# A graph network's opening: node statistics in four groups, row numbers and the addition of beta on GpSimd

### What is the reference?

```python
h = relu(layernorm(x))
# layer 0
ei = concat([h[src], edge_attr])
msg = sigmoid(ei @ Wg + bg) * (relu(ei @ W1 + b1) @ W2 + b2)
out = segment_sum(msg, dst) + h
x = x + layernorm(out) * gamma + beta
h = relu(layernorm(x))
# layer 1: projections of the nodes for each type, gathered by edge
fwd = mean over dst of (h @ Wf[type])[src] + forward_bias
bwd = mean over src of (h @ Wb[type])[dst] + backward_bias
x = x + 2 * (h @ Wl) + self_bias + fwd + bwd
```

### What was edited?

The rows of x are loaded, and their statistics taken, in groups of 4, 6, 7 and 8 blocks instead of 10 and 15. Eight weight and bias loads are issued by SyncE instead of ScalarE. ScalarE takes one square root early. GpSimd makes the row numbers (`row_src`, `row_dst`) and adds beta to all 25 blocks in one instruction, after all blocks are normalised and before it waits for the table; before, VectorE did this in two parts, before and behind the edge tiles of layer 0. VectorE's remaining edge preparation is spread in smaller pieces over the blocks.

```diff
-XA = 10
+XG = (0, 4, 10, 17, NB)
@@ sync
-            for c, (b0, b1_) in enumerate(((0, XA), (XA, NB - 1))):
+            for c, (b0, b1_) in enumerate(zip(XG[:-1], XG[1:-1] + (NB - 1,))):
                 sp.dma_start(res[:, b0:b1_, :], x[b0 * P:b1_ * P, :].rearrange("(b p) f -> p b f", p=P)).then_inc(s_x[c], 16)
...
+            for n, w in enumerate((W1, Wg)):
+                for h in range(2):
+                    sp.dma_start(wbraw[h * DE:(h + 1) * DE, n * H:(n + 1) * H], w[H:H + DE, :]).then_inc(s_w, 16)
+            sp.dma_start(w2raw.rearrange("p (k f) -> p k f", k=HK), W2.rearrange("(k p) f -> p k f", p=P)).then_inc(s_w, 16)
+            for d, bias in enumerate((b2, bbias)):
+                sp.dma_start(bias_raw[:, d, :], bias.to_broadcast([2, H])).then_inc(s_w, 16)
+            sp.dma_start(bias_raw2[:, 0, :], b2.to_broadcast([2, H])).then_inc(s_w, 16)
             for b in range(NB):
                 sp.wait_ge(s_tabc, b + 1)
@@ gpsimd
+            pool.wait_ge(s_idx, 48)
+            nc.gpsimd.tensor_copy(src_f[:, :], src_t[:, :])
+            nc.gpsimd.tensor_copy(scr[1], typ_i).then_inc(s_etab, 1)
+            pool.wait_ge(s_etab, 1)
+            nc.gpsimd.tensor_scalar(scr[1], scr[1], float(NPAD), None, ALU.mult).then_inc(s_etab, 1)
+            pool.wait_ge(s_etab, 2)
+            pool.wait_ge(s_eblk, 1)
+            nc.gpsimd.tensor_tensor(src_f[:, :], scr[1], src_f[:, :], ALU.add).then_inc(s_etab, 1)
+            nc.gpsimd.tensor_tensor(key[:, :], scr[1], dst_f[:, :], ALU.add).then_inc(s_etab, 1)
+            pool.wait_ge(s_etab, 4)
+            nc.gpsimd.tensor_copy(row_src[:, :], src_f[:, :])
+            nc.gpsimd.tensor_copy(row_dst[:, :], key[:, :]).then_inc(s_rows, 1)
             reduce_windows(0)
+            pool.wait_ge(s_rows, 1)
+            pool.wait_ge(s_w, 16 * NW)
+            pool.wait_ge(s_h[0], NB)
+            nc.gpsimd.tensor_tensor(res[:, :, :], res[:, :, :], beta_b[:, :].unsqueeze(1).to_broadcast([P, NB, H]),
+                                    ALU.add).then_inc(s_beta, 1)
             for k in range(TS):
                 pool.wait_ge(s_tabst[k], 16 * -(-(NB - k) // TS))
-            pool.wait_ge(s_idx, 48)
             nc.gpsimd.tensor_copy(slot[:, 0:2, :].rearrange("p a j -> p (a j)"), src_t[:, 0:2 * J]).then_inc(s_plan, 1)
@@ scalar
+            act.wait_ge(s_eps, 1)
+            nc.scalar.activation(first_root[:, :], eps_t[:, :], ACT.Sqrt, bias=eps_t[:, 0:1])
...
-            sqrt_var(0, 0, 0, XA)
+            sqrt_var(0, 0, 0, XG[1])
             normalise(0, 0, res, ACT.Relu)
             normalise(0, 1, res, ACT.Relu)
             for b in range(NB):
-                if b == 6:
-                    sqrt_var(0, 1, XA, NB)
+                if b + 3 in XG[1:-1]:
+                    c = XG.index(b + 3)
+                    sqrt_var(0, c, XG[c], XG[c + 1])
@@ vector
+            input_statistics(0)
+            ln_scales(0, 0, 0, XG[1])
...
             for b in range(NB):
                 evacuate_hT(0, b)
                 if b >= 1:
                     store_table(b - 1)
-                if b == 1:
+                if b + 4 in XG[1:-1]:
+                    input_statistics(XG.index(b + 4))
+                elif b + 3 in XG[1:-1]:
+                    c = XG.index(b + 3)
+                    ln_scales(0, c, XG[c], XG[c + 1])
+                elif b == 2:
+                    numbers()
+                elif b == 5:
                     edge_blocks()
-                elif b == 2:
-                    window_extremes(0, scr[0])
-                elif b == 4:
-                    dve.wait_ge(s_x[1], 16)
-                    dve.wait_ge(s_xlast, 16)
-                    ln_statistics(0, res, XA, NB)
-                elif b == 6:
-                    ln_scales(0, 1, XA, NB)
                 elif b == 8:
-                    edge_tables()
-                elif b == 11:
-                    edge_rows()
-                elif b == 14:
+                    edge_numbers()
+                elif b == 10:
+                    block_max(scr[0])
+                elif b == 12:
+                    block_min(0, scr[0])
+                elif b == 17:
                     dve.wait_ge(s_w, 16 * NW)
                     split([wbs[:, c, :] for c in range(2)], wbraw)
...
-            add_beta(0, NB // 2 + 1)
             features_low(0, 0)
...
-            add_beta(NB // 2 + 1, NB)
             messages(ST - 1, 1)
...
+            dve.wait_ge(s_beta, 1)
             for g in range(NB // GB + 1):
                 if g < NB // GB:
                     ln_statistics(1, acc, GB * g, GB * (g + 1))
```

More of the change, by code:

```diff
@@ L82, in gnn_program @@
         ones_c = sb("ones_c", [P, 1])
+        first_root = sb("first_root", [P, 1])
         ws = sb("ws", [P, 2, 2, 2 * H], F32R)
@@ L169, in gnn_program @@
         s_memset = sem("s_memset")
-        s_x = [sem(f"s_xin{k}") for k in range(2)]
+        s_x = [sem(f"s_xin{k}") for k in range(len(XG) - 1)]
         s_wt = sem("s_wt")
@@ L176, in gnn_program @@
         s_idx = sem("s_idx")
+        s_eps = sem("s_eps")
+        s_eblk = sem("s_eblk")
+        s_etab = sem("s_etab")
+        s_rows = sem("s_rows")
+        s_beta = sem("s_beta")
         s_w = sem("s_w")
@@ L457, in normalise @@
             def normalise(k, b, src, func):
-                if k == 0 and b in (0, XA):
-                    act.wait_ge(s_norm[k], 1 + b // XA)
+                if k == 0 and b in XG:
+                    act.wait_ge(s_norm[k], 1 + XG.index(b))
                 elif k == 2 and b % GB == 0:
@@ L880, in window_extremes, with block_max, block_min @@
             def window_extremes(k, blk):
-                v = blk.rearrange("p (s j) -> p s j", j=J)
-                nc.vector.tensor_reduce(wred[:, 0, :], v, AX.X, ALU.max)
-                link(nc.vector.tensor_reduce(wred[:, 1, :], v, AX.X, ALU.min))
+                block_max(blk)
+                block_min(k, blk)
+            def block_max(blk):
+                nc.vector.tensor_reduce(wred[:, 0, :], blk.rearrange("p (s j) -> p s j", j=J), AX.X, ALU.max)
+            def block_min(k, blk):
+                link(nc.vector.tensor_reduce(wred[:, 1, :], blk.rearrange("p (s j) -> p s j", j=J), AX.X, ALU.min))
                 nc.vector.tensor_scalar(wred[:, 1, :], wred[:, 1, :], -1.0, None, ALU.mult).then_inc(s_wmm[k], 1)
@@ L900, in windows @@
                                                op0=ALU.mult, op1=ALU.subtract).then_inc(s_win[k], 1)
+            nc.vector.memset(eps_t[:, :], EPS).then_inc(s_eps, 1)
             nc.vector.memset(res[:, NB - 1, :], 0.0).then_inc(s_xzero, 1)
@@ L904, in _ @@
             link(nc.vector.memset(ones_k[:, :].bitcast(F32), 1.0))
-            nc.vector.memset(eps_t[:, :], EPS)
             link(nc.vector.memset(ones_c[:, :], 1.0))
@@ L927, in _, with numbers @@
             dst_blk, key_i = row_src[:, :], key[:, :].bitcast(I32)
-            def edge_blocks():
+            def numbers():
                 dve.wait_ge(s_memset, 1)
@@ L932, in edge_blocks, with edge_numbers @@
                 link(nc.vector.tensor_copy(iota[:, :], slot_iota))
+            def edge_blocks():
                 dve.wait_ge(s_idx, 48)
                 link(nc.vector.tensor_scalar(dst_blk, dst_i, 7, None, ALU.logical_shift_right))
+            def edge_numbers():
                 nc.vector.tensor_copy(scr[0], dst_blk)
                 link(nc.vector.tensor_copy(dst_f[:, :], dst_i))
[L938 to L945, removed]
+                nc.vector.memset(ones_c[:, :], 1.0).then_inc(s_eblk, 1)
             def edge_keys():
+                dve.wait_ge(s_rows, 1)
                 link(nc.vector.tensor_scalar(key_i, src_t[:, :], 4096, 16, ALU.bitwise_or, ALU.logical_shift_left))
@@ L952, in _, with input_statistics @@
             link(nc.vector.memset(acc[:, :, H:AW], 0.0))
-            dve.wait_ge(s_x[0], 16)
-            ln_statistics(0, res, 0, XA)
-            ln_scales(0, 0, 0, XA)
+            def input_statistics(c):
+                dve.wait_ge(s_x[c], 16)
+                if XG[c + 1] == NB:
+                    dve.wait_ge(s_xlast, 16)
+                ln_statistics(0, res, XG[c], XG[c + 1])
+            input_statistics(0)
+            ln_scales(0, 0, 0, XG[1])
             dve.wait_ge(s_wthi, 1)
@@ L1108, in add_further @@
                     add_block(hi)
-            def add_beta(b0, b1_):
-                part = res[:, b0:b1_, :]
-                link(nc.vector.tensor_tensor(part, part, beta_b[:, :].unsqueeze(1).to_broadcast([P, b1_ - b0, H]), ALU.add))
-            add_beta(0, NB // 2 + 1)
             features_low(0, 0)
```

### What does the profiler show before the change?

How to read it: one execution, slowest core, us unless ns; L and a number is a source line. 1 busy time by engine, 2 the same in 40 slices (tenths; PEclk the granted TensorE clock), 3 DMA queues, 4 the chain that set the end, 5 groups by cost and what they waited for, 6 DMA issues and landing times.

```text
span 3746.5 us, 72813 instructions
## 1 busy us (share of the span) xinstructions
PE 3218.7 (86%) x21136; PEld 2766.2 (74%) x21137; DVE 2458.5 (66%) x3369; ACT 1001.8 (27%) x1563; POOL 2494.5 (67%) x3139
## 2 busy tenths in 40 slices
PE   5999999999999996999877778878867778777776
PEld 4999999999999995787656666656756666665654
DVE  6899999999999998887665663223254444444433
ACT  3455555555555554443111111111120000000000
POOL 1777777777777770001777777777777777777775
PEclk8999999999999998999998999999989999999999
DMA  5666666666666662565555557555543333333333
GB/s 167 171 174 179 171 178 171 177 167 176 173 172 172 170 171 74 197 209 190 164 164 163 166 165 175 167 156 166 165 116 105 105 105 105 105 105 105 105 105 114
DMA packets 322755, 569.99 MB, mean 152 GB/s; under 512 B 73896, under 2 KB 218392, under 8 KB 322584
## 3 DMA queue, kind: packets, MB, share of 16 engines
q0 software_dynamic: 137984, 411.19, 39.6%
q1 hardware_dynamic: 182732, 154.33, 13.0%
q10 hardware_dynamic: 1868, 2.52, 0.2%
HBM read 452.43 MB, written 115.41 MB: 152 GB/s over the span
## 4 chain that ended last, share of the span: by engine, by line
PE 43%; POOL 27%; issue 13%; DVE 11%; DMA 2%; DVEq 1%; ACT 1%; POOLq 0%; ACTq 0%
POOL hr L429 17%; PE pc L679 14%; PE pa L689 9%; PE pu L669 5%; POOL fa L429 4%; PE pg L653 4%; DVE tops L1229 4%; DVE key L1232 4%; PE pu L661 3%; POOL ws L429 2%; POOL rows_b L429 1%; PE pc L641 1%; POOL rows_a L429 1%; PE pu L786 1%; PE pg L786 1%
## 5 line engine op out<-in xcount | busy, mean ns | idle before, releaser
L410 POOL DMA_INDIRECT fa<-ptab,slot x784 | 775.9, 990 | 327.3 <-issue 256.3
L429 POOL DMA_INDIRECT hr<-proj,row_dst x784 | 741.5, 946 | 238.7 <-issue 237.5
L429 POOL DMA_INDIRECT fa<-proj,row_src x400 | 379.4, 949 | 466.5 <-DMA proj<-fa 343.4
L679 PE MATMUL pc<-ws,hr 128*128 128x256 f32 x4704 | 606.5, 285 | 0.0
L679 PEld LDWEIGHTS pc<-ws,hr 128*128 128x128 f32 x4704 | 573.5, 190 | 0.9 <-issue 0.9
L689 PE MATMUL pa<-fa,onehot 128*128 128x256 f32 x904 | 242.7, 418 | 126.5 <-issue 60.5
L689 PEld LDWEIGHTS pa<-fa,onehot 128*128 128x128 f32 x904 | 180.5, 207 | 185.5 <-issue 158.0
L731 PE MATMUL pu<-hr,fa 128*128 128x258 f32 x1056 | 248.0, 387 | 78.2 <-issue 42.4
L1013 DVE SCALAR_TENSOR_TENSOR fa<-pc,base,src_f 128x1024 f32<-128x1024 f32 (+1 forms) x210 | 261.8, 1248 | 74.8 <-issue 63.6
L1046 DVE TENSOR_TENSOR acc<-acc,pa 128x256 f32 x196 | 82.2, 419 | 341.7 <-PE pa L689 339.8
L731 PE MATMUL pg<-hr,fa 128*128 128x258 f32 x1040 | 241.5, 384 | 64.3 <-issue 49.6
(11 more groups left out here) (167 smaller groups left out, 5654.7 us busy)
## 6 DMA issues: line engine op xcount, KB each, us to landing
proj<-fa SPq DMA_DIRECT2D x400, 256.0 KB, 2.4
fa<-in_ea_t SPq DMA_DIRECT2D x196, 128.0 KB, 3.6
fa<-ptab,slot POOLq DMA_INDIRECT x784
hr<-proj,row_dst POOLq DMA_INDIRECT x784, 2.8
fa<-in_Wrel SPq DMA_DIRECT2D x32, 256.0 KB, 3.1
ptab<-fa SPq DMA_DIRECT2D x25, 256.0 KB, 2.0
fa<-proj,row_src POOLq DMA_INDIRECT x400, 3.1
ws<-proj,row_src POOLq DMA_INDIRECT x192, 2.9
```

What stands on the lines that cost most here:

```text
L410: pool.indirect_dma_start(pbuf[:, n % 2, j, :], None, ptab[:, :], bass.IndirectOffsetOnAxis(ap=slot[:, n, j:j + 1], axis=0)).then_inc(s_ga ...
L429: pool.indirect_dma_start(buffer[:, j, 0:H], None, table, bass.IndirectOffsetOnAxis(ap=rows[:, J * s + j:J * s + j + 1], axis=0)).then_inc ...
L679: last = nc.tensor.matmul(pc[:, j, :], uT[:, par, a, j // 2, kk, j % 2 * P:(j % 2 + 1) * P], w2s[:, c, kk, :], start=False, stop=(j == jj ...
```

### How fast was the old version?

| | |
|---|---|
| time, median of 3 | 3745.6 us (3744.02 to 3746.81) |
| profiled execution | 3748.35 us, span 3746.5 us |
| PE busy | 3218.7 us (86%) |
| DVE busy | 2458.5 us (66%) |
| POOL busy | 2494.5 us (67%) |
| ACT busy | 1001.8 us (27%) |
| mean granted TensorE clock | 0.974 of full speed |
| 0 to 15.2 us | DVE 5.64 us busy, ACT 3.91, PE 0.00; DMA 273 GB/s |
| 15.2 to 73.4 us | PE 46.92 us busy, DVE 42.19, ACT 21.97, POOL 1.47; DMA 143 GB/s |
| 73.4 to 95.6 us | PE 9.53 us busy, DVE 17.11, ACT 5.07, POOL 17.33; DMA 161 GB/s |

### Faster or slower?

New time over old: 1.0022, so close to no change.

| | before | changed |
|---|---|---|
| median | 3745.99 us (3741.21 to 3749.75, 28 runs) | 3754.02 us (3749.38 to 3758.16, 28 runs) |
| ratio | | 1.0022, 95% interval [1.0016, 1.0028] |
| profiled execution's span | 3746.5 us | 3750.6 us |

The change made the kernel 8 us slower.

A forecast was written before the change was run, and what follows sets the result against it. GpSimd's gathers pace the first edges; TensorE is full from about 110 us. Opening terms -5 - 4 + 1.5 + 3.3 = -4.2, with less disturbed gathers about -5 us, gave 3740.8 us, range 3732 to 3747.

The forecast's parts named there:

- 3.3 us given back: Before the first gather: GpSimd's addition of beta, estimated at about 14.5 us, replaces 11.2 us, losing about 3.3 us.
- The reach of the argument: Whole kernel: time saved ahead of the first gather should reach the end nearly whole, since later stages follow in order.
- Start: Opening: first normalised block ready near 10 us, identity matrix at 10.9, against first transposes at 15.98; about 5 us gained.
- Loop: Loop over the blocks: smaller statistics pieces stop TensorE less each, and row numbers leave VectorE; 4 us gained.
- The table's stores: Opening: SyncE issues eight more loads ahead of the table's first store, with a four-deep staging ring; 1.5 us lost.
- The way to the other side: Opening: GpSimd's addition at 3 ns an element and VectorE held up over SBUF cost 10 us more, 3751 us; slower 0.05.

### Why was the prediction wrong?

The prediction added up four terms of the opening, -4.2 us, and took 5 us off the time. The kernel got 8 us slower, 1.0022 [1.0016, 1.0028]. Of these 13 us, about 6 are a term that was not in the sum, and nearly 7 are, by the profiles, terms of the opening that were mis-sized.

**Main cause.** The kernel got slower chiefly because GpSimd's addition of beta stands between two reductions over the partitions. The addition and the reductions need different configurations of GpSimd. Before, GpSimd was configured for the reduction once, at 11.5 us, and kept it through copies and gathers. In the changed kernel it is changed back for the addition and changed again at 2739 us, where GpSimd idles 6.04 us ahead of the second reduction. All 784 backward gathers wait behind that reduction, and they pace the kernel to its end (one each 1.25 us, 979 us in all). One added addition of 0.18 us in the kernel before brought the same 6.04 us and made it 1.0017 [1.0008, 1.0026]. A reduction put in the changed kernel's idle time between the layers took the gap away and left 1.0007 [0.9998, 1.0016].

The Trainium skill's "GPSIMD Engine Reference", section "Instruction dispatch", says that the first call of a freshly loaded GpSimd routine pays some 6 us (5.95 measured there from the MODIFY_POOL_CONFIG on) with no instruction of its own in the profile. The traces here agree: from the MODIFY_POOL_CONFIG instructions to the second reduction it was 5.8 us in the changed kernel and in the kernel with the added addition, and 6.1 with two groups, at 6.04 to 6.34 us of idle time.

**The second cost** is the addition itself on the way to the first gather. The prediction had this right: it estimated 14.5 us for 6,400 elements a partition from one affine select of 128 elements (0.29 us), against 13.84 us measured. That the rate of another operation fitted was partly luck: GpSimd's cast of 784 elements took 0.84 us, 1.07 ns an element, half as much. It had 3.3 us given back; from the last normalised block to the end of the copy of slots it was 14.4 us (65.23 to 79.59 us) against 11.2 before, 3.2 us more. With beta back on VectorE the first gather began at 78.11 us instead of 80.53, the gap at 2739 us was gone too, and the kernel's time was that of before, 1.0000 [0.9991, 1.0009]. What this second cost alone adds to the whole time was not measured.

For the same thing, the "GPSIMD Engine Reference" of the Trainium skill, section "Elementwise — side-by-side cycle accounting", gives 4.50 us for 2,048 elements, which would be an estimated 14.1 us here; the trace's 13.84 us agrees.

Point by point:

- *The reach of the argument: time saved ahead of the first gather reaches the end nearly whole.* This is the step that failed. The sum was taken only from the opening, and an engine's configuration outlives the opening. Whether a gain at the first gather would have reached the end was not put to the test, since there was none: the changed kernel's first gather came 2.4 us later. That its profile all the same led by 2.0 us at 2738 us comes from the slow start of layer 0 in the other profile: the kernel with the one added addition, with the opening of before, had its 32nd gather 3.7 us earlier than that profile (128.85 against 132.56 us). The term of about 6 us was not in the sum at all, and it also accounts for most of the slowdown.
- *Start, 5 us gained because the first block would be normalised as soon as the identity matrix was there:* 2.7 us (first transposes at 13.29 us instead of 15.98). The statistics of four blocks were early, but ScalarE's next instruction, the cast of the weights, waited for the load of the bias rows until 10.86 us (4.21 us of idle time), and the square root of the variances stands behind the cast.
- *Loop, 4 us gained because smaller pieces of statistics would stop TensorE less:* mis-sized and of the wrong sign. From the first transposes to the start of the last matmul, the loop took 58.2 us instead of 56.3. TensorE's waits for VectorE ahead of the products came to 9.6 us instead of 9.8: one wait of 5.30 us became two of 3.28 and 3.63 with smaller ones. The statistics moved into the loop grew from 15 blocks to 21. Behind each of the two stops the clock was at 1.2 GHz (from 32.2 to 39.0 and from 52.7 to 56.1 us), where before it was so once (32.8 to 39.6). The mean from 13 to 73 us was 0.91 instead of 0.94, and the same matmuls took 2.1 us more. The other runs bear this out: in the two with four groups the matmuls took 50.6 and 50.5 us and the loop 60.2 and 59.7, in the two with two groups 46.3 and 47.5 us and the loop 56.0 and 55.1.
- *The table's stores, 1.5 us given back because SyncE issues eight more loads ahead of them:* nothing. The first store was issued at 20.15 us, earlier than before (21.34), and VectorE's stagings never waited for a stage.
- *The way to the other side:* it gave 3751 us, but for a slower addition (3 ns an element; it took 2.16) and for VectorE held up by it. VectorE was held up once: two subtractions of edge features lasted 4.01 us beside the addition instead of 0.76, one of them 3.68. That cost the gathers nothing, and TensorE then waited for a gather until 89.48 us all the same. The slowdown came by a way that was not named; that 3751 us lies near the measured time is luck.

The account of the first gather closes: 2.7 us gained at the start, 1.9 lost in the loop and 3.2 lost behind the last normalised block make 2.4 us later, which is what the profile shows (80.53 against 78.11 us), where the sum had 4.2 us earlier. With about 6 us for the configuration that makes 8.4 us, against 8.0 in the medians. This is a sum of profiled pieces, and only the 6 us are borne out by whole times.

What stays open is how the part of the opening carries over to the end. From the first gather to the 32nd the profiled execution of the kernel before took 54.5 us and the five others 49.8 to 52.7, so single profiles do not settle a term of 2 us.

### What carries over to other kernels?

Before elementwise work goes to GpSimd, look at what else GpSimd does in the whole program. Work of another kind between two reductions costs a change of configuration at the second, wherever that stands; put such work ahead of the first reduction, as the row numbers are here, or repeat a small reduction where the engine idles. And one long stop of TensorE need not be worse than two shorter ones: count the waits, and look at the granted clock behind each.

### What did the runs show of the hardware?

- Ahead of the second reduction GpSimd idled 6.04 us (6.34 with two groups) behind a change of configuration, whether it came from an addition of 6,400 elements or of one. Iota, memset, affine select, cast, multiplication and addition needed no change between them, and copies and indirect gathers needed none behind a reduction (by the pairs of MODIFY_POOL_CONFIG in the six traces).
- The extra reduction of one number a partition took 6.78 us where the two others took 1.4 to 1.5, though its configuration pair stood 102 us earlier, at the start of a long wait:

```profile
1516.71 6.78 POOL L461 PARTITION_ALL_REDUCE tiny<-tiny  x1 [102.39 <-DVE acc L1252]
```

  Whether part of the change falls into the instruction there was not tried.
- GpSimd's addition of two fp32 operands took 2.16 ns an element (13.84 us for 6,400); VectorE's took 1.09 (3.62 us for 3,328).
- Beside GpSimd's addition (65.42 to 79.26 us) one VectorE subtraction of two operands in SBUF took 3.68 us instead of 0.42, and so it did in the two other runs with this addition (3.50 and 3.60 us), but in no run without it. VectorE's instructions that read one operand from PSUM kept their 0.42 and 0.69 us beside it.
- Around the end of each stop of TensorE of 3.3 us or more within the loop, its granted clock was at 1.2 GHz for 3.4 or 6.8 us, in all six traces (stops of 3.3, 3.6, 5.3 and 6.5 us); otherwise it was at 2.4 GHz from 24 to 73 us.
